# Cross steps: transposes as products with the identity on 64x64 tiles, without the masked quarter of the probabilities

**Profiler page.** One profiled execution on the slowest core, in us unless ns is written; L12 is line 12 of the kernel. 1 busy time (PEld: TensorE's weight loads), 2 busy tenths in 40 slices (PEclk: granted clock), 3 DMA queues, 4 the chain that ended last, 5 costly groups with the idle time before them and its releaser, 6 DMA issues.

```text
span 501.2 us, 16034 instructions
## 1 busy us (share of the span) xinstructions
PE 489.6 (98%) x5874; PEld 442.6 (88%) x5874; DVE 348.6 (70%) x1503; ACT 360.2 (72%) x1147; POOL 249.6 (50%) x248
## 2 busy tenths in 40 slices
PE   7988999999999999999999999999999999999997
PEld 7877998998899898898899899899989989988796
DVE  5988877887754454688785576576658667566786
ACT  4388676867776688976876887787687779677832
POOL 2797678667853333322652463345165236333650
PEclk9999999999999999999999999999999999999999
DMA  8501110111010410000000000000002000000001
GB/s 272 201 3 42 46 43 4 42 44 40 5 67 1 151 40 3 22 2 2 6 20 1 2 23 3 1 22 1 3 1 85 3 23 2 1 23 3 1 1 65
DMA packets 11348, 16.55 MB, mean 33 GB/s; under 512 B 784, under 2 KB 9360, under 8 KB 11280
## 3 DMA queue, kind: packets, MB, share of 16 engines
q1 hardware_dynamic: 11280, 15.60, 9.3%
HBM read 13.50 MB, written 2.10 MB: 31 GB/s over the span
## 4 chain that ended last, share of the span: by engine, by line
PE 81%; DVE 7%; ACT 5%; issue 3%; POOL 1%; DMA 1%; SPq 0%; ACTq 0%; DVEq 0%; POOLq 0%
PE ps_p L415 14%; PE ps_p L417 12%; PE ps_p L416 12%; PE ps_o L441 8%; PE ps_s L599 5%; PE ps_t L478 4%; PE ps_x L415 3%; PE ps_x L416 3%; PE ps_x L417 3%; ACT prob L989 3%; PE ps_p L537 2%; PE ps_p L619 2%; PE ps_p L618 2%; PE ps_x L654 2%; PE ps_x L655 2%
## 5 line engine op out<-in xcount | busy, mean ns | idle before, releaser
L989 ACT ACTIVATE prob<-prob,mx 128x128 f32<-128x128 f32 x384 | 148.9, 393 | 24.1 <-DVE mx L1347 23.9
L1762 POOL TENSOR_TENSOR prob<-prob,rc 128x512 f32<-128x512 f32 x96 | 103.0, 1081 | 112.8 <-DVE rc L1354 110.9
L989 ACT ACTIVATION_READ_ACCUMULATOR prob<-prob,mx 128x1 f32 x384 | 73.6, 192 | 0.0
L971 ACT ACTIVATE probT<-ps_t 128x512 f32<-128x512 f32 x96 | 52.0, 596 | 20.6 <-PE ps_t L478 18.1
L1347 DVE CUSTOM_DVE_ANT_0 prob<-ps_s,mask_c 128x128 f32<-128x128 f32 x256 | 56.8, 286 | 8.1 <-issue 5.1
L1358 DVE TENSOR_TENSOR ol<-ps_o,oh 128x512 fp32r<-128x512 f32 x48 | 32.7, 681 | 30.9 <-ACT oh L971 30.9
L1769 POOL TENSOR_TENSOR ropec<-ropec,ropes 128x256 f32<-128x256 f32 x64 | 46.4, 751 | 4.6 <-DVE ropes L1375 3.3
L1846 POOL TENSOR_TENSOR grstd<-gvareps,neghalf 128x1 f32<-128x1 f32 x16 | 8.8, 549 | 60.0 <-DVE gvareps L1545 60.0
L1850 POOL TENSOR_TENSOR g<-g,lnw_bc 128x1024 f32<-128x1024 f32 x14 | 33.6, 2403 | 8.1 <-DVE g L1550 8.1
L415 PE MATMUL ps_p<-ch,w 128*128 128x256 f32 x128 | 36.5, 285 | 0.7 <-ACT q_t L1113 0.2
L971 ACT ACTIVATE oh<-ps_o 128x512 fp32r<-128x512 f32 x48 | 28.4, 591 | 11.5 <-PE ps_o L441 10.2
(11 more groups left out here) (260 smaller groups left out, 1656.2 us busy)
## 6 DMA issues: line engine op xcount, KB each, us to landing
stage<-wx SPq DMA_DIRECT2D x8, 512.0 KB, 3.5
craw<-ctxT SPq DMA_DIRECT2D x8, 256.0 KB, 2.9
out<-x_sb SPq DMA_DIRECT2D x7, 256.0 KB, 2.2
x_sb<-x SPq DMA_DIRECT2D x1, 1536.0 KB, 9.8
w1raw<-wqkv SPq DMA_DIRECT2D x2, 512.0 KB, 6.9
fraw<-wfcT SPq DMA_DIRECT2D x1, 1024.0 KB, 5.3
fraw<-wprojT SPq DMA_DIRECT2D x1, 1024.0 KB, 7.8
x_sb<-x SPq DMA_DIRECT2D x2, 256.0 KB, 4.1
```

The source lines that it names most:

```text
L971: return nc.scalar.activation(out, in_, ACT.Copy)
L989: last = nc.scalar.activation(p, p, ACT.Exp, bias=mx[:, t % 4, h:h + 1], scale=-1.0, accum_out=sm[:, t % 4, h:h + 1])
L1762: tt(p, p, bcast(rc[:, t % 4, :], P), ALU.mult).then_inc(ph.normed, 1)
```

**Timings so far.**

- time, median of 3: 502.7 us (502.54 to 502.98)
- time of the profiled execution: 502.99 us
- its span: 501.2 us
- TensorE (PE) matmul busy: 489.6 us (98%), 5874 instructions
- TensorE weight load (PEld) busy: 442.6 us (88%)
- VectorE (DVE): 348.6 us (70%)
- ScalarE (ACT): 360.2 us (72%)
- GpSimd (POOL): 249.6 us (50%)
- share of TensorE in the chain that ended last: 81%
- granted TensorE clock: full in all 40 slices

**Reference program.**

```python
qh = (q @ w_q.T).reshape(b, n, H, D_K).transpose(0, 2, 1, 3)   # n = 128 tokens, H = 16, D_K = 64
kh, vh = ...                                                   # the same of the context
scores = jnp.einsum('bhid,bhjd->bhij', qh, kh) / math.sqrt(D_K)
causal = jnp.tril(jnp.ones((n, n), dtype=bool))
scores = jnp.where(causal[None, None], scores, -jnp.inf)
attn = jax.nn.softmax(scores, axis=-1)
out = jnp.einsum('bhij,bhjd->bhid', attn, vh)
...
x = x + _L0_xattn_ref(_layernorm(x), ctx_1024, ctx_1024, ...)
x = x + _L0_ffn_ref(_layernorm(x), ...)      # gelu(x @ ternary(W_fc).T), layernorm, @ ternary(W_proj).T
```

**Change tried.** In the cross steps each transpose of 64 rows x 128 columns becomes two ordinary float32 products with the identity, each of which writes 64 rows of the output: the stationary operand is a 64x64 block. This holds for the probabilities, the norm's blocks that are mixed with them, and `g`. Of the probabilities, the product for the key half that the causal mask empties is left out (`(r + h) % 2 == 0`), except in the first group, which writes all of the banks once. The self-attention steps keep `tr`.

```diff
--- before.py
+++ after.py
@@ -446,14 +446,20 @@
 
                 def block(r, c):
                     rows, j, h = slice(HD * r, HD * r + HD), c // TH, c % TH
-                    return nc.tensor.transpose(ps_t[r][:, c * HD:(c + 1) * HD],
-                                               prob[rows, (2 * w + j) % 4, h * P:(h + 1) * P], ident[rows, rows])
+                    for k in range(1 if (r + h) % 2 == 0 else 2):
+                        last = mm(ps_t[r][HD * k:HD * k + HD, c * HD:(c + 1) * HD],
+                                  prob[rows, (2 * w + j) % 4, h * P + HD * k:h * P + HD * k + HD], ident[rows, rows],
+                                  start=True, stop=True)
+                    return last
 
                 def ln_block(r, k):
                     rows, b, c = slice(HD * r, HD * r + HD), k // DC, k % DC
                     at = c * GT + b * T + HD * r
-                    return nc.tensor.transpose(ps_x[:, at:at + HD], ln.norm.xn[rows, b, c * P:(c + 1) * P],
-                                               ident[rows, rows])
+                    for half in range(2):
+                        last = mm(ps_x[HD * half:HD * half + HD, at:at + HD],
+                                  ln.norm.xn[rows, b, c * P + HD * half:c * P + HD * half + HD], ident[rows, rows],
+                                  start=True, stop=True)
+                    return last
                 for k in range(12):
                     if k < 4:
                         low = ln_block(0, k)
@@ -479,6 +485,22 @@
                                                        prob[rows, (2 * w + j) % 4, h * P:(h + 1) * P],
                                                        ident[rows, rows])
                 last.then_inc(ph.transposed, 1)
+
+            def tr_64(i, w):
+
+                first = isinstance(i, int) and i == 0 and w == 0
+                for j in range(2):
+                    for h in range(TH):
+                        c = j * TH + h
+                        for k in range(2):
+                            for r in range(2):
+                                if k == 1 and (r + h) % 2 == 0 and not first:
+                                    continue
+                                rows = slice(HD * r, HD * r + HD)
+                                last = mm(ps_t[r][HD * k:HD * k + HD, c * HD:(c + 1) * HD],
+                                          prob[rows, (2 * w + j) % 4, h * P + HD * k:h * P + HD * k + HD],
+                                          ident[rows, rows], start=True, stop=True)
+                last.then_inc(X.transposed, 1)
 
             def project_out(ph, i, b, wh, wl, nj, bank):
                 pe.wait_ge(ph.ol_ready, i * ph.W + ph.blocks_of(b))
@@ -642,10 +664,12 @@
             def c_tr_64(m, b):
 
                 for j in range(FC):
-                    for r in range(2):
-                        rows = slice(HD * r, HD * r + HD)
-                        last = nc.tensor.transpose(ps_p[r][:, j * HD:(j + 1) * HD], g[b][rows, j * P:(j + 1) * P],
-                                                   ident[rows, rows])
+                    for k in range(2):
+                        for r in range(2):
+                            rows = slice(HD * r, HD * r + HD)
+                            last = mm(ps_p[r][HD * k:HD * k + HD, j * HD:(j + 1) * HD],
+                                      g[b][rows, j * P + HD * k:j * P + HD * k + HD], ident[rows, rows],
+                                      start=True, stop=True)
                 last.then_inc(C.gt_ready, 2)
 
             def c_out(m, b, bank):
@@ -831,7 +855,7 @@
                     pe.wait_ge(ln.xn_ready, n + 1)
                     tr_with_ln(X, i, w, ln, n)
                 else:
-                    tr(X, i, w)
+                    tr_64(i, w)
                 if mo is not None:
                     c_tr_waits(mo, w // 2, freed, count)
                     c_tr_64(mo, w // 2)
```

**Estimate beforehand.** The prediction took TensorE as the bound, busy for 98% of the span. Plain, g and mixed groups together added 18 to 27 us, with nothing given back, for a forecast of 524 us, range 514 to 533; slower had chance 0.93.

**Outcome.** Slower: a run takes 3.2% more time than it did.

| | before | after |
|---|---|---|
| median | 502.76 us | 518.91 us |
| ratio, 95% interval | 1 | 1.0316 (1.0303 to 1.0329) |
| span of the profiled execution | 501.2 us | 516.8 us |
| PE instructions | 5874 | 7658 |

What follows compares the result with a forecast made beforehand.

Steps and rivals of the forecast that it cites:

- TensorE's time lands on the end one for one: Where the change acts, TensorE is busy for 98% of the span, so longer transposes lengthen the kernel almost one for one.
- Two instructions for one: A transpose is one instruction, a float32 product two: groups of 16, 16 (g) and 24 (mixed) become 48, 64 and 80.
- Its rival: A product with the identity stays one instruction; 24 at 20 ns take 0.49 us, ending at 502 us; the same: chance 0.03.
- The busiest tile sets a group's time: In changed groups, the tile with most instructions sets the time: 0.95 us plain (16 on it), 0.95 g (16), 1.4 mixed (24).
- the lower bound of the sum: Changed groups at 53 ns per busiest-tile instruction plus 0.1 us: 0.41, 0.35, 0.5 us more per plain, g, mixed group; 18 us.
- 53 ns because 64 columns move: Price of a product instruction on one tile, taken from 64 more moving columns in the scores costing 276 - 223 = 53 ns.
- The sum: Added time of 21 plain groups (8.6 to 10.7 us), 10 of g (3.5 to 8), 11 mixed (5.5 to 8.8): 18 to 27 us.
- The upper bound: Changed groups at 20 ns for each instruction plus 0.1 us: 1.05 us plain, 1.4 g, 1.7 mixed; 27 us added together.

**Why the prediction was right, with one mechanism misread.**

**The main cause.** In these traces a transpose of a float32 block is one instruction, and an ordinary float32 product with the identity is two, each with its own load of the stationary block (the operand that is loaded and stays in place). On a 64x64 tile each of the two takes 55 to 58 ns (0.88 us for 16, 1.86 for 32), so the busiest tile, which has 16 of them in a plain group of probabilities, needs 0.88 us, where the 16 transposes on 64x128 tiles took 0.54 (0.64 with the change of tile shape ahead of the scores). In the same way g went from 0.60 to 0.97 us and a group mixed with a norm from 0.90 to 1.39. Over 32 groups that adds up to 16.0 us, and the span grew by 15.6: TensorE is busy for 98% of it, so next to nothing is hidden. With the same products on the old 64x128 tiles, masked quarter included, the kernel took 561.8 us, 58 more than the kernel before. On the 64x64 tiles, four at once and with shorter loads, the same products took 523.1 us, and with the masked quarter left out 518.9. The loss is from the kind of instruction, not from the tiles.

**TensorE's time lands on the end one for one.** Right: the changed groups, summed through the timeline, give the difference of the spans within 0.4 us. The wait for the probabilities, outside the groups, fell by 0.9 us.

**Two instructions for one.** Right. The trace shows 640 instructions for the 320 products of g. Its rival, that a product with the identity stays one instruction and nothing is lost, did not come about. With products of the upper 16 bits read as bfloat16, which are one instruction each, the kernel took 492.3 us in one execution, below the 503.5 of the kernel before. Part of that gain is not from the halved number: each of these instructions also took 34 ns on its tile instead of 58 (0.54 us for 16 and 1.86 for 32).

**The busiest tile sets a group's time.** Right, as the lower bound of the sum. With the masked quarter put back (64 instructions in a group instead of 48) a group of probabilities alone still took 1.76 us with its scores; with key half 1 left out altogether (32 instructions) it took 1.75. So the quarter that the mask empties, which the change leaves out, saves nothing by TensorE's pace: the two tiles of the other half set the time. Putting it back cost 4.2 us all the same, not in the pace but in five stretches that grew by 0.5 to 1.3 us each, with a pause in each for which the profile shows no releaser. Each pause ended 1.3 to 1.5 us after a packet of instructions had landed, so late instructions are the likely cause, which no run isolates.

**53 ns because 64 columns move.** This step failed in its reason, and its number was near by luck. The prediction took the price of an instruction from what 64 more moving columns cost in the scores. With only 32 moving columns in each product the kernel took 518.6 us, the same. With stationary blocks of 128 columns instead of 64, and the same 64 moving ones, an instruction took 115 ns on its tile instead of 55, and its load record was 188 ns long instead of 133. What sets the pace is the load of the float32 stationary block, about 0.86 ns a column and instruction (188 less 133 ns for 64 columns). The two numbers agreed only because 64 more moving columns happened to cost about as much, 53 ns, as 64 more stationary ones. The Trainium skill, "TensorE: Matmul & The Clock Gate", section "LDWEIGHTS (loading the stationary operand)", puts a load at P/1.2 ns for P columns, whatever the rows; that is 53 and 107 ns for 64 and 128 columns. The float32 products agree (55 and 115 ns an instruction with what lies between). The other two kinds do not, and there the measurement decides. The bfloat16 products with 64 stationary columns took 34 ns each on their tile. The transpose loads 128 columns with a record of 138 ns, and 8 of them took 0.54 us on a tile, 68 ns each; its 16 blocks took 0.54 us against 1.84 for products on the same tiles, 3.4 times. The same page, section "Terms", names a transpose mode "4× faster for FP32"; the 3.4 are near it and no more.

**The sizes.** The sum gave 18 to 27 us and 16.2 came, below the sum though inside the range of 514 to 533 us. Two terms were too high. The upper bound let each instruction cost 20 ns, as in the scores; but half of those moved 128 columns, and g's 64 instructions went at 0.97/64 = 15 ns each, so that g cost +0.37 us and not up to +0.8, and a mixed group +0.49 and not up to +0.8. And all 21 plain groups were compared with 0.54 us; nine of them stand right ahead of the scores and took 0.64 before, of which 0.1 was the change of tile shape that the new tiles spare. They lost 0.28 us each instead of the forecast 0.41, and the ten ahead of g lost 0.34, as a group took 0.88 us where 0.95 was forecast. The lower bound of 17.6 us, less 9 x 0.13 = 1.2 and 10 x 0.07 = 0.7, is within a microsecond of the measured 16.2.

**Why not transposes on 64x64 tiles.** This was not run. The Trainium skill, "TensorEngine Tiling (Array Packing)", section "Restrictions", says that column tiling disables the transpose mode for float32 input; no run here shows it. It would explain why small tiles come only with products, and the measurements say what that exchange costs.

**What to carry to other kernels.**

Price a replacement of transposes by products per tile, not per block: count the instructions that the busiest tile gets, a float32 product as two, each at the load of its stationary columns (here 55 to 58 ns for 64 columns and 115 for 128), and compare with what the transpose takes now, the change of tile shape at its neighbours included. Work left out on tiles that are not the busiest saves nothing of a group's pace, unless the products that stay can be spread over the tiles; what it saved here, 4.2 us, were pauses in the densest stretches. When the moving side is short, look at the record of the weight load first: if it grows with the stationary columns and the pace with it, narrower moving operands will not help.

**What the runs showed of the hardware that was not expected.**

- The pace of float32 products with 64 moving columns is set by the stationary load: 55 to 58 ns an instruction on a tile with 64 stationary columns, 115 with 128, and no change when the moving columns go from 64 to 32.
- With as many stationary columns, an instruction of a float32 product takes longer than a transpose or a bfloat16 product, and its load record is longer (188 ns against 138, and 133 against 107). Per instruction and tile, a float32 product with 128 stationary columns took 115 ns and a transpose with as many 68 ns (0.54 us for 8); with 64 stationary columns a float32 product took 58 ns and a bfloat16 one 34.
- Four 64x64 tiles take float32 instructions at 15 ns each in all (64 in 0.97 us) and bfloat16 ones at under 10 ns (56 in 0.54 us), so neither the queue nor the dispatch is the limit down to there.
- A change from 64x128 tiles to 64x64 tiles between neighbouring blocks cost 0.1 us (0.64 against 0.54 us for the same 16 transposes).
- With 64 instructions in each group of probabilities, five of the densest stretches grew by 0.5 to 1.3 us, 4.35 us in all, by pauses without a recorded releaser. Each pause ended 1.3 to 1.5 us after a packet of instructions had landed, and so did two such pauses in the run with half of the moving columns. That the instructions came late is likely; no run isolates it, and the cause stays open.
